# Reordering the step from layer 0's aggregation to layer 1's products in a two-layer graph network kernel

## The diff under test

The high parts of items 0 and 1 are made by ScalarE in the unit (7, 0), and their low parts by VectorE in the units (7, 0) and (7, 1). Three weight low parts of the last k (positions 4, 5, 6 of `TORDER`, that is products 5, 6 and 4) are made by VectorE behind the last unit instead of in (7, 0). The scale of the self weights (ws1) is computed behind the low parts of the items, and its wait in ScalarE stands behind layer 1's first product loop. The computation of the scale of h and the sum for item 5 (`s_sum(0, 5)`) swap places. TensorE waits for each weight's low part by itself and spreads the maximum of h behind product 1 instead of behind product 0. ScalarE makes item 5 ahead of the copy of product 0, and items 6, 7 and 8 behind it.

```diff
--- before.py
+++ after.py
@@ -764,14 +764,14 @@
             with pe.Else():
                 neighbours(True)
 
-            pe.wait_ge(t_low, ITEMS * HK)
-
             def product(phase, e):
 
                 p, m = ORDER7[e]
                 b = 3 * (p % 2) + {1: 0, 6: 0, 7: 0, 4: 0, 2: 1, 5: 2, 3: 2}[m]
                 pe.wait_ge(item_low, NP7 * phase + e + 1)
                 if phase == 0:
+                    if p == 0:
+                        pe.wait_ge(t_low, ITEMS * (HK - 1) + TORDER.index(m) + 1)
                     if m == 1 and p >= 2:
                         pe.wait_ge(z_low, 4 * (p - 1))
                     if m in (6, 3, 7):
@@ -798,7 +798,7 @@
 
             for e in range(NP7):
                 product(0, e)
-                if e == 0:
+                if e == 1:
                     pe.wait_ge(diag_ready, 4)
                     pe.matmul(ps[:, 6, 0:P], ones[:], hdiag, start=True, stop=True).then_inc(diag_spread, 1)
 
@@ -1016,11 +1016,12 @@
                         ws1_sums(q // 2 + 1)
                     if q == 0:
                         act.wait_ge(scale_ready, 4)
+                    if f == KT - 1 and n == 0:
+                        act.wait_ge(h32_ready, 3 * f + 1)
+                        item(0, 0)
+                        item(0, 1)
                     for i in STEP7[q % 4] if 0 <= q < 4 * HK else ():
                         t_item(0, q // 4, i)
-                    if f == KT - 1 and n == 0:
-                        act.wait_ge(h32_ready, 3 * HK)
-                        item(0, 0)
 
             def z_item(i):
 
@@ -1031,21 +1032,24 @@
                 else:
                     act.wait_ge(c_made, MADE3.index((p, m)) + 1)
                 if i == 0:
-                    act.wait_ge(scale_ready, 6)
+                    act.wait_ge(scale_ready, 5)
                 act.activation(z1[0][:, t, half], ps[:, 3 * (p % 2), :] if m == 4 else made[MADE3.index((p, m)) % 2],
                                ACT.Copy,
                                scale=c("s_z1")).then_inc(z_high, 1)
 
             act.wait_ge(h32_ready, 3 * KT)
             act.wait_ge(h_tail_zero, 1)
-            for e in range(1, ITEMS):
+            for e in range(2, 5):
                 item(0, e)
             for e in range(NP7):
                 p, m = ORDER7[e]
-                if e + ITEMS < NP7:
-                    item(0, e + ITEMS)
+                for g in {0: (5,), 1: (6, 7, 8)}.get(e, (e + ITEMS,)):
+                    if g < NP7:
+                        item(0, g)
                 if m in (1, 5, 6):
                     act.wait_ge(product_done, e + 1)
+                    if e == AT7[0, 5]:
+                        act.wait_ge(t_low, ITEMS * HK)
                     if p:
                         act.wait_ge(c_made, MADE3.index((p - 1, {1: 2, 5: 7, 6: 3}[m])) + 1)
                     act.activation(kept[{1: 0, 5: 1, 6: 2}[m]], ps[:, 3 * (p % 2) + (2 if m == 5 else 0), :],
@@ -1053,6 +1057,7 @@
                 else:
                     z_item(MADE7.index((p, m)))
 
+            act.wait_ge(scale_ready, 6)
             for k in range(HK):
                 for i in range(ITEMS):
                     t_item(1, k, i)
@@ -1445,35 +1450,36 @@
                     if (f, n) == (6, 2):
                         dve.wait_ge(ws1_summed, 2 * KT)
                         tensor_max("ws1", 2 * KT, MC["ws1"])
-                    if (f, n) == (7, 1):
-                        scale("ws1")
-                        signal(scale_ready)
                     u = 3 * f + n - 6
-                    if 1 <= u <= 4 * HK:
+                    if f == KT - 1 and n < 2:
+                        item_lows(0, n)
+                    elif 1 <= u <= 4 * HK:
                         t_lows(0, (u - 1) // 4, STEP7[(u - 1) % 4])
                     if u % 4 == 0 and 0 <= u < 4 * HK:
                         for i in range(4):
                             t_sum4(0, u // 4, i)
-            item_lows(0, 0)
-            hmax(KT - 1, 2)
+            t_lows(0, HK - 1, (4,))
             dve.wait_ge(h_tail_zero, 1)
             s_sum(0, 2)
-            item_lows(0, 1)
-            s_sum(0, 3)
+            hmax(KT - 1, 2)
             dve.wait_ge(hmax_done, 3 * KT)
             link(dve.tensor_reduce(c("maxh"), hmx[:], AX.X, ALU.max))
             dve.tensor_scalar(hdiag, ident[:], c("maxh"), None, ALU.mult).then_inc(diag_ready, 1)
+            s_sum(0, 3)
             item_lows(0, 2)
+            t_lows(0, HK - 1, (5, 6))
             s_sum(0, 4)
             item_lows(0, 3)
-            s_sum(0, 5)
             dve.wait_ge(diag_spread, 4)
             link(dve.tensor_reduce(c("allh"), ps[:, 6, 0:P], AX.X, ALU.max))
             pow2("hs", c("allh"))
             link(dve.tensor_scalar(c("s_z1"), c("r_hs"), 2.0 ** -9, None, ALU.mult))
             signal(scale_ready)
+            s_sum(0, 5)
             for e in range(4, ITEMS):
                 item_lows(0, e)
+            scale("ws1")
+            signal(scale_ready)
 
             def z_low_part(i):
```

## What the kernel has to compute

```python
def _sage_layer(h, edge_src, edge_dst, deg_inv, W_self, W_neigh, b):
    msg = h[edge_src]
    agg = segment_sum(msg, edge_dst, num_segments=h.shape[0])
    mean = agg * deg_inv[:, None]
    return h @ W_self + mean @ W_neigh + b
...
h = relu(_sage_layer(x, ..., W_self0, W_neigh0, b0))
out = _sage_layer(h, ..., W_self1, W_neigh1, b1)
x = layernorm(x + out)
```

## The kernel as it stood

| | |
|---|---|
| time, median of 3 runs | 660.97 us (660.38 to 836.02) |
| span of the profiled execution | 658.7 us |
| busy: PE | 621.9 us (94%) |
| busy: DVE | 481.7 us (73%) |
| busy: ACT | 291.8 us (44%) |
| chain that ended last | PE 73%, DVE 17%, DMA 3%, ACT 3%, issue 2% |
| L794 PE MATMUL ps<-xz,wn x600 | 133.6 us, mean 382 ns, idle before 5.9 us (DVE wn L1417 4.0) |
| L736 PE MATMUL ps<-A,zh x480 | 84.7 us, mean 340 ns |

### One profiled run, no edit

One profiled execution on the slowest core, in us unless ns is written; L12 is line 12 of the kernel. 1 busy time (PEld: TensorE's weight loads), 2 busy tenths in 40 slices (PEclk: granted clock), 3 DMA queues, 4 the chain that ended last, 5 costly groups with the idle time before them and its releaser, 6 DMA issues.

```text
span 658.7 us, 10999 instructions
## 1 busy us (share of the span) xinstructions
PE 621.9 (94%) x3288; PEld 324.3 (49%) x3288; DVE 481.7 (73%) x1195; ACT 291.8 (44%) x528; POOL 120.0 (18%) x199
## 2 busy tenths in 40 slices
PE   4789999998999999999999799999999999999994
PEld 3645545544666666655555444444444444444442
DVE  7898688868877777459799986664366689676743
ACT  6674634344344444315767545443232212255542
POOL 4002327532233333300000000000042232000000
PEclk9799999999999999999999999999999999999998
DMA  8705000000000000044544000000345431611111
GB/s 326 261 32 224 1 2 0 0 1 1 0 1 1 0 0 0 2 161 138 186 155 128 34 0 1 0 2 1 107 181 192 165 148 53 237 65 64 66 65 56
DMA packets 14991, 50.35 MB, mean 76 GB/s; under 512 B 2488, under 2 KB 2648, under 8 KB 14944
## 3 DMA queue, kind: packets, MB, share of 16 engines
q1 hardware_dynamic: 14944, 49.77, 21.1%
HBM read 40.45 MB, written 9.31 MB: 76 GB/s over the span
## 4 chain that ended last, share of the span: by engine, by line
PE 73%; DVE 17%; DMA 3%; ACT 3%; issue 2%; SPq 1%; DVEq 0%; ACTq 0%
PE ps L794 24%; PE ps L697 15%; PE ps L831 13%; PE ps L669 13%; PE ps L588 5%; DMA ws<-in_L_gnn_W_neigh 2%; DVE xz L1409 2%; DVE scratch L1360 2%; DVE hmx L1353 1%; DVE wn L316 1%; DVE scratch L1367 1%; DVE wn L1417 1%; DVE table L1433 1%; PE ps L750 1%; SPq L390 1%
## 5 line engine op out<-in xcount | busy, mean ns | idle before, releaser
L794 PE MATMUL ps<-xz,wn 128*128 128x512 f16 x600 | 133.6, 382 | 5.9 <-DVE wn L1417 4.0
L669 PE MATMUL ps<-wn,xz 128*128 128x512 f16 x480 | 115.0, 378 | 2.8 <-DVE wn L316 1.4
L697 PE MATMUL ps<-xz,ws 128*128 128x420 f16 (+1 forms) x576 | 116.1, 339 | 0.0
L859 ACT ACTIVATE scratch<-ps 128x240 uint16<-128x240 f32 x160 | 58.6, 370 | 113.7 <-PE ps L588 112.1
L1169 DVE TENSOR_SCALAR lohot<-iota_lo,table 125x128 f16<-125x128 f16 x320 | 89.8, 281 | 25.1 <-PE ps L588 24.7
L506 POOL TENSOR_TENSOR A<-A,scratch 128x120 int32 x160 | 73.5, 459 | 181.8 <-ACT scratch L859 176.2
L1171 DVE TENSOR_SCALAR scratch<-iota_q,table 125x240 f16<-125x240 f16 x320 | 105.1, 328 | 0.3 <-issue 0.3
L794 PEld LDWEIGHTS ps<-xz,wn 128*128 128x128 f16 x600 | 58.9, 98 | 78.1 <-issue 8.2
L736 PE MATMUL ps<-A,zh 128*128 128x420 f16 (+1 forms) x480 | 84.7, 340 | 0.0
L831 PE MATMUL ps<-wn,A 128*128 128x512 f16 x200 | 75.8, 379 | 0.0
L831 PE MATMUL ps<-ws,A 128*128 128x512 f16 x200 | 75.8, 379 | 0.0
(11 more groups left out here) (193 smaller groups left out, 664.0 us busy)
## 6 DMA issues: line engine op xcount, KB each, us to landing
ws<-in_L_gnn_W_neigh SPq DMA_DIRECT2D x16, 512.0 KB, 4.4
zh<-in_x SPq DMA_DIRECT2D x9, 512.0 KB, 7.6
scratch<-in_x SPq DMA_DIRECT2D x9, 512.0 KB, 3.3
ws<-in_L_gnn_W_neigh SPq DMA_DIRECT2D x4, 1024.0 KB, 16.7
ws<-in_L_gnn_W_self SPq DMA_DIRECT2D x4, 1024.0 KB, 8.8
ws<-in_L_gnn_W_self SPq DMA_DIRECT2D x8, 512.0 KB, 3.6
wn<-in_L_gnn_W_self SPq DMA_DIRECT2D x8, 512.0 KB, 4.7
partial<-scratch SPq DMA_DIRECT2D x8, 512.0 KB, 3.1
```

The lines of the kernel that those rows point to most:

```text
L669: ins = pe.matmul(ps[0:TP, 2 * r + half, :], lhs(a, k, t), w[:, k, b, half * HD:(half + 1) * HD], start=(k == 0 and a == 0 and b == 0), st ...
L697: ins = pe.matmul(ps[:, b, 0:CH[n]], ws[:, k, a, bass.ds(f * P, P)], xT[h][:, k, CO[n]:CO[n] + CH[n]], start=(k == 0 and a == 0 and h == 0 ...
L794: ins = pe.matmul(ps[:, b, :], slot[:, k, a, :], Tm[m][:, k, w, :], start=(m in (1, 2, 5) and k == 0 and a == 0 and w == 0), stop=(k == HK ...
L859: act.activation(stage[0:TP, r], ps[0:TP, 8 - banks + r % banks, 0:HN].rearrange("p (j w) -> p j w", j=JT), ACT.Copy).then_inc(counts_copi ...
```

## Expected

VectorE's in-order work up to the first made sum was taken to bind. New waits of 0.9 + 0.6 = 1.5 us plus about 0.4 us for a lower clock, added to the kernel before, gave 662.9 us, range 659.3 to 665.6 us.

## Timing with the edit

The edit hardly moved the run time (+0.42%).

The changed kernel takes 664.71 us (median of 17 runs, 663.07 to 667.28) against 661.22 us for 17 runs of the kernel before, measured alongside. One of those, of 836.02 us, is a slow run and is left out of the ratio. The ratio is 1.0042, 95% interval 1.0026 to 1.0058: about 2.8 us slower, with 1.7 to 3.8 us inside the interval. The two medians lie 3.5 us apart, which is inside it too.

What follows compares the result with a forecast made beforehand.

Steps and rivals of the forecast that it cites:

- The gain ahead of the products: Layer 1's first products: product 0 starts as the last unit ends; products 0 to 2 gain up to 5 us, lost at product 4.
- The strongest rival: Ahead of product 4: VectorE's order does not hold it; 3.98 us and 1.8 us both kept, giving about 655.3 us.
- The first VectorE wait: Unit (7, 0): VectorE, free at 370.65 us, waits for item 0's high part behind the relu until near 371.6 us: 0.9 us.
- The second: Item 5's sum behind the scale of h: VectorE waits some 0.6 us while ScalarE makes item 5, copies product 0, makes item 6.
- VectorE binds here: Up to the first made sum: VectorE, almost without a gap from 370.65 to 386.67 us, decides when product 4 starts.
- The waits: VectorE's two new waits up to the first made sum: 0.9 + 0.6 = +1.5 us, and as much on product 4.
- the clock term: Behind TensorE's idle ahead of product 4: a lower clock costing up to 1.8 us, counted at a quarter, about 0.4 us.

## Afterwards

### Why the prediction was right

The forecast was a slightly slower kernel, 662.9 us in a range of 659.3 to 665.6. The measured time is 664.71 us, ratio 1.0042 (1.0026 to 1.0058).

**Main cause.** Layer 1's fifth product (number 4; the count starts at 0) can't start until VectorE has gone through its own queue up to the first sum of two products (the first made sum) and on to the sum for item 9, which ScalarE then turns into an item before it copies the product that number 4 needs. The change took no VectorE work out of that stretch and put new waits into it. Measured from the scaling of unit (7, 0), the first made sum went from 17.65 to 19.43 us and product 4 from 21.27 to 23.04 us: +1.77 us. On top of that, TensorE's two new waits (2.80 and 2.33 us) are followed by a lowered clock on products 4 and 5, which cost another 1.08 us. The sum, 2.85 us, is what the end of the product loop moved by, and nothing behind it gave any back. The timed difference is 0.0042 x 661 = 2.8 us (the medians, 664.71 and 661.22, lie 3.5 apart).

**The gain ahead of the products is real and worth nothing.** I said that product 0 would start as the last unit ends instead of 3.98 us later, and that the gain would be lost at product 4. It started 0.68 us behind the last unit. With both new VectorE waits removed and the early items kept, product 0 still started 3.6 us earlier than in the kernel before, and TensorE then waited 1.01 us ahead of product 3 and 4.58 us ahead of product 4, which began at 21.40 us; the kernel took 663.03 us, ratio 1.0020 (1.0006 to 1.0034). The strongest rival, that TensorE's idle time there and the clock loss behind it count by themselves, is refuted by that run. (The rival was put at 655.3 us; its own terms give 660.97 - 3.98 - 1.8 = 655.2.)

**The first VectorE wait, called 0.9 us.** Item 0's high part was put behind the relu of unit (7, 0), so VectorE, free by then, waited for it. It waited 0.97 us. With that high part ahead of the relu alone the first made sum came 1.06 us earlier and so did the end of the loop; the kernel took 663.25 us, ratio 1.0029 (1.0015 to 1.0044).

**The second, called 0.6 us.** With item 5's sum behind the scale of h, ScalarE makes item 5, copies product 0 and makes item 6 in a row, and VectorE follows at that pace. The low parts of items 4, 5 and 6 started 0.78 and 1.00 us apart instead of 0.6 each: 0.58 us. With that sum moved back ahead of the scale they were 0.6 us apart again, and the first made sum came at 17.78 us. The two waits, by what their removal gave, are 1.06 and 0.59 us. The remaining 0.13 us of the 1.78 is mostly a gap in front of the final maximum of h, where the next instruction started 0.61 us behind the one before it instead of 0.50. Removing both waits brought product 4 forward by 1.64 us but the end of the loop by only 0.76 us, since the wait ahead of product 4 had grown to 4.58 us and the clock loss behind it from 1.08 to 1.96 us (the end of the loop 2.09 us behind the kernel before, product 4 only 0.13).

**That VectorE binds here** is shown by taking work from it: with the scale of the self weights and a factor for the node tiles (0.88 and 0.9 us of small VectorE instructions) moved to a later step, and both waits gone, product 4 started 1.74 us earlier than without that move, and the kernel took 659.81 us, ratio 0.9975 (0.9961 to 0.9990), faster than the kernel before. Its product 4 and its end of the loop both came 1.6 us earlier than in the kernel before. That relief without the early items was not run, but nothing of the 1.6 us is left for them. The Trainium skill, on the page "TensorE: Matmul & The Clock Gate" (Architectural detail), calls ScalarE's and VectorE's queues strict FIFO; by that rule nothing behind a waiting instruction can run ahead of it. The traces here agree: a wait of 0.97 us at one low part moved all VectorE work behind it.

**The term that was mis-sized is the clock.** I priced a lower clock behind TensorE's waits at up to 1.8 us and counted a quarter of it, 0.4 us; it came and cost 1.08 us. In the changed kernel the granted clock was 0.67 from 385 to 390 us, behind the wait ahead of product 3, and 0.80 to 0.84 around products 4 and 5, which took 7.03 us instead of 5.34. In slices of 1 us it fell to 0.50, the 1.2 GHz level, both times. The other 0.6 us of these 1.7 were absorbed three products later: there the kernel before, and the one with fillers, wait for a VectorE sum (0.45 us by the profile, 0.6 by the starts of the products), and the changed one, being later, no longer does. With filler matmuls in both waits the clock stayed at 1.00, product 4 started at the same 23.04 us, products 4 and 5 took 5.34 us, and the loop ended 1.08 us earlier. That kernel took 661.95 us, ratio 1.0002 (0.9989 to 1.0014), which is 2.6 us better; the part beyond 1.08 us lies 90 us later, where a wait of 1.50 us without a known cause is missing in its profile, and is not shown to be the clock's. In the kernel before, the lowered clock had fallen on product 0 (4.44 us instead of 2.64), where it was hidden, since product 4 had to wait for VectorE anyway. The change moved the idle time, and the clock loss behind it, from a place where both were free to one where both count. The same page of the Trainium skill (What's actually happening) says that the chip sets this clock by how busy the matmul engine has been recently. These traces agree in kind, since in this step the clock fell only behind waits. But the length of a wait didn't tell whether it would: behind waits of 2.80 and 2.33 us in the changed kernel the clock was lowered, behind one of 2.84 us, in the kernel with the two small VectorE jobs moved out, it was not.

The waits were sized well (1.5 forecast, 1.77 measured at product 4). With the clock term at its measured size the sum would have been 661.2 + 1.5 + 1.1 = 663.8 us, against a measured 664.71. A quarter of 1.8 us was a guess and not a reading: what the clock would do could not be read off the rows of the kernel before, and the range covered it.

### What to carry to other kernels

Before moving work to close an idle gap of the busiest engine, follow the next few waits of that engine: if one of them hangs on another engine's in-order queue that has no gap, the idle time only moves there, and a new wait in that queue delays the engine behind it in full, here 1.06 us for 1.06 us. Where that queue has no gap to begin with, only an order that moves work out of the stretch shortens the step; here 1.8 us of it moved out gave 1.74 us. And when an idle gap of TensorE is moved, the lowered clock behind it moves too; look at whether it lands on work that something waits for. And before a timed gain is put down to one effect, compare the stages that the edit should not touch: the fillers' 2.6 us were 1.08 us in the step and the rest elsewhere.

### What had not been expected of the hardware

- Two waits of TensorE of nearly the same length had different outcomes: 2.80 us ahead of product 3 in the changed kernel was followed by a granted clock of 0.67 (385 to 390 us), 2.84 us ahead of product 4, in the kernel with two small VectorE jobs moved to a later step, by 1.00. Even a wait of 2.27 us ahead of product 3, in the kernel with item 0's high part ahead of the relu, was followed by 0.66. Twenty-six filler matmuls in the waits kept it at 1.00.
- TensorE stands idle for 1.26 to 1.67 us behind the first six matmuls of the second pass of the products, with the self weights (at 563.30 us in the changed kernel) in five of the six profiles, with no engine named that it waits for. The kernel with fillers does not show it. What it is was not tried.
- Product 0 started 0.68 us behind the last unit of the aggregation though its item had been ready for longer (item 0's low part ended at 373.86 us, the last unit at 374.74). In the other four kernels with early items the gap was 0.53 to 0.85 us, and the profile names different releasers for it. A loop of the program ends there; what the time is spent on was not tried.
